# Graph kernel on one core: keep rows in 13 pieces on SyncE's queue, a search in 20 steps, and no matmul bursts inside stage 1

## The chip, the cores and the metric

The kernel runs on one core of a Trainium2 chip. The metric is the device time of one execution in microseconds (us), the median of three runs: 1385.92 us for the kernel before (1382.99 to 1390.29). Each engine has a queue of its own and waits on semaphores; the clock of TensorE (PE) is granted by the chip, and the profile shows it as a share of 2.4 GHz, so that 1.00 is 2.4 GHz and 0.50 is 1.2 GHz.

## The reference

There are 3125 nodes with 32 features and 53,125 edges, sorted by their destination. Two layers, each followed by a layer norm.

```python
x = h[src]; y = h[dst]; c = w_comp[etype]
xb = jnp.einsum('ei,bio->ebo', x, weight)            # 16 bases
msg = jnp.einsum('eb,ebo->eo', c, xb)
x_hat = x @ A1_w.T + A1_b
y_hat = y @ A2_w.T + A2_b + rel_emb[etype]
a = jnp.tanh(jax.nn.relu(jnp.sum(x_hat * y_hat, axis=-1) / scale))
nei = jax.ops.segment_sum(a[:, None] * msg, dst, num_segments=N)
last_e = jax.ops.segment_max(jnp.arange(E, dtype=jnp.int32), dst, num_segments=N)
curr = h[src[last_e]] @ self_loop_weight
h_new = relu(where(in_deg > 0, nei + curr, 0));  x1 = layernorm(h + h_new)
# second layer: segment_sum(weight * (x1[dst] - x1[src]), src), then layernorm
```

## The kernel before, in words

**Ahead of stage 1** the edges are sorted on the chip (up to about 160 us). Tables go to DRAM: src_tab (a node's features and its first projection), type_tab (the edges' types), keep_tab (1 where an edge has the same destination as the one before it, 0 where a segment starts), fill_tab (the second projection of a node, at the first of its edges).

**Stage 1** is the first layer. The edges lie in 4 streams; a group is 128 edges of each, and there are 104 groups. The program goes by slots: in slot t each engine does its part for group t and for the groups around it (`it(1)` is group t + 1, `it(-1)` group t - 1).

- GpSimd (POOL) gathers the source rows, 4 indirect DMAs per group (L650, into one of 4 buffers gx). Group t may be gathered once turn_p1 of group t - 4 is done, which frees its buffer. After each of groups 4 to 18 it also issues one gather of a chunk row (L636), for the search below. When all groups are through it issues 25 gathers curr (L662), then 25 gathers nei (L667) that need all of the stage's sums stored; stage 2 follows from those.
- SyncE (SP) loads types_b (L539) and fill (L544) of group t + 3 and stores the sums of group t - 2 (L549).
- PE, in this order in slot t: rep for bases 0 and 1 (L795), comp of t + 1 (L840), the messages of t - 1 (L809), rep for bases 2 and 3 (L795), the score (L801), then for t + 1 the turned rows (L817), p1 (L823), fill (L828) and rel (L833), and last the turned sums (L851).
- VectorE (DVE): times_x multiplies rep into z, four times (L1256); weigh (L1277) and add_up (L1283) for group t - 1; fill_y (L1261), add_rel (L1267), multiply_y (L1272) for group t + 1. Both scans multiply by keep_all, the keep rows laid over all partitions.
- ScalarE (ACT) makes the one-hot of the types (L946, L949) and copies PSUM.

**keep_all** comes in three parts (8, 32 and 64 groups), 4 DMAs each on ACT's queue (L989), all issued ahead of stage 1.

**The search** for the last source (find_last_src, L1309 to L1314) turns chunk rows into the node of each segment's last edge. It is done in five calls between DVE's slots 4, 5, 11, 15 and 20 and the slots behind them. One call is 5 products, a reduction and two small steps.

**Bursts.** Before stage 1 PE runs 16 matmuls of zeros (128x512, L781) once the first group has been gathered, and the same burst stands between slots at 8, 16, 24, 52 and 76 (warm_up, L874).

**Stage 2** gathers again on POOL (L676) and adds up on PE (L889).

## Time and profile before

| | |
|---|---|
| median of 3 runs | 1385.92 us |
| the profiled execution's own time | 1394.96 us |
| its span, first to last instruction | 1393.2 us |
| mean granted clock of PE over the span | 0.897 |
| busy share of PE, DVE, ACT, POOL | 82%, 76%, 61%, 66% |
| stage 1, first to last gather L650 issued | 164.05 to 748.48 us |
| gathers curr, then nei | from 749.73, from 783.31 us |
| gathers of stage 2 | 822.3 to 1364.1 us |

A busy share is an average over stages with different limits, so the chain of waits and single stretches are read for what bounds a stage. A figure in brackets behind a timeline row is the idle time ahead of it on its engine and what ended it; "issue" is time in which nothing that the profile shows was waited for. "SPq" and "ACTq" are DMA issues.

### The profile page before, as it was taken

To read this page: it belongs to the slowest core of one execution; us is meant where nothing else is said; L and a number is where in the kernel's file an instruction comes from. 1 tells how busy PE (TensorE), PEld (TensorE's weight loads), DVE (VectorE), ACT (ScalarE), POOL (GpSimd) and SP (SyncE) were. 2 spreads that over 40 slices of the span, in tenths; PEclk is the share of its full clock that TensorE was granted. 3 is DMA by queue.
4 is the path that set the end of the run, shared out by engine and by line. 5 is a ranking of instruction groups with operands and counts; after the bars stand their busy time and mean duration, and the time that the engine had idled before them with its cause. 6 is when DMAs were issued, how large, how long until landed. Compare 5 with 4: busy or idle time off the path is not lost.

```text
span 1393.2 us, 34336 instructions
## 1 busy us (share of the span) xinstructions
PE 1141.9 (82%) x11263; PEld 673.6 (48%) x11270; DVE 1060.4 (76%) x2841; ACT 847.7 (61%) x1444; POOL 919.6 (66%) x962
## 2 busy tenths in 40 slices
PE   5995059999999999999997009999999889998995
PEld 2443024544454555555554006666666666666663
DVE  8988526668688878878888347887888778887886
ACT  6872023445466656656664017888888778887883
POOL 3005746676577777777777757777777777777771
PEclk9997555769799999999998559999999999999998
DMA  6502464454455556565554011111111111111110
GB/s 218 123 0 44 82 143 87 94 101 92 79 111 112 110 108 110 110 110 110 111 110 75 16 21 13 14 14 13 14 14 14 13 13 14 14 14 13 14 14 15
DMA packets 214061, 86.84 MB, mean 62 GB/s; under 512 B 188764, under 2 KB 204391, under 8 KB 213700
## 3 DMA queue, kind: packets, MB, share of 16 engines
q0 software_dynamic: 36912, 45.90, 19.2%
q1 hardware_dynamic: 176130, 36.14, 12.9%
q10 hardware_dynamic: 974, 4.23, 1.4%
q8 instruction: 24, 0.39, 0.1%
q14 instruction: 21, 0.17, 0.0%
HBM read 67.07 MB, written 19.13 MB: 62 GB/s over the span
## 4 chain that ended last, share of the span: by engine, by line
POOL 35%; PE 25%; DVE 19%; issue 16%; DMA 3%; DVEq 1%; ACT 0%; POOLq 0%; SPq 0%
POOL gx L676 29%; DVE z L1256 5%; PE ps L809 4%; PE ps L795 3%; PE ps L817 3%; DVE arena L1178 3%; PE ps L801 3%; DVE arena L1179 3%; PE ps L823 3%; PE ps L833 2%; DVE yT L1261 2%; POOL arena L662 2%; PE ps L828 2%; POOL arena L667 2%; DVE valT L1277 1%
## 5 line engine op out<-in xcount | busy, mean ns | idle before, releaser
L889 PE MATMUL ps<-arena 128*128 128x272 bf16 (+2 forms) x3744 | 502.6, 287 | 113.9 <-ACT arena L1014 93.4
L650 POOL DMA_INDIRECT gx<-src_tab,sidx x416 | 395.9, 952 | 171.0 <-issue 120.8
L676 POOL DMA_INDIRECT gx<-x_tab,idx_dst x416 | 411.7, 990 | 139.8 <-issue 132.0
L889 PEld LDWEIGHTS ps<-arena 128*128 128x128 bf16 x3744 | 342.1, 98 | 274.9 <-DVE arena L1391 134.6
L1391 DVE TENSOR_TENSOR arena<-arena 128x1020 bf16<-128x1020 bf16 x416 | 284.5, 684 | 21.7 <-DVE arena L1428 21.4
L1256 DVE TENSOR_TENSOR z<-ps,xsT 128x512 f32<-128x512 f32 x416 | 273.2, 678 | 22.3 <-PE ps L795 15.3
L1011 ACT ACTIVATE arena<-iota_k,arena 128x384 bf16<-128x384 f32 x416 | 230.0, 600 | 1.2 <-PE ps L889 1.2
L1014 ACT ACTIVATE arena<-arena,ones 128x1536 bf16<-128x1536 bf16 x104 | 163.8, 1575 | 3.4
L795 PE MATMUL ps<-compT,rep 48*128 48x512 bf16 x416 | 136.4, 411 | 0.0
L809 PE MATMUL ps<-z,base_w 128*32 128x128 f32 x3328 | 123.1, 293 | 0.5 <-ACT sum_rows L970 0.5
L955 ACT ACTIVATE compT<-ps 48x512 bf16<-48x512 f32 x104 | 61.5, 591 | 95.9 <-PE ps L840 95.9
L946 ACT ACTIVATE type_hot<-types_b,type_neg 86x512 bf16<-86x512 bf16 x104 | 73.8, 710 | 60.3 <-DMA types_b<-type_tab 60.0
L1400 DVE TENSOR_SCALAR arena<-iota_lx,arena 128x340 bf16<-128x340 bf16 x416 | 108.4, 303 | 0.0
L809 PEld LDWEIGHTS ps<-z,base_w 128*32 128x32 f32 x3328 | 91.7, 116 | 27.9 <-issue 22.7
L1261 DVE TENSOR_TENSOR_SCAN yT<-keep_all,yT,ps 128x128 f32<-128x128 f32 (+1 forms) x103 | 49.4, 480 | 72.6 <-PE ps L833 64.9
L1408 DVE TENSOR_TENSOR arena<-gx,w_all 128x136 f32<-128x136 f32 x104 | 31.3, 301 | 91.8 <-DMA gx<-x_tab,idx_dst 91.8
L1005 ACT ACTIVATE arena<-arena 128x136 bf16<-128x136 f32 x104 | 33.0, 317 | 105.0 <-DVE arena L1408 105.0
L629 POOL DMA_INDIRECT fill_tab<-arena,start_u x25 | 25.4, 1017 | 101.4 <-ACT arena L935 94.1
L931 ACT ACTIVATE arena<-ps 128x1424 bf16<-128x1424 f32 x52 | 70.5, 1357 | 21.7 <-PE ps L720 18.3
L801 PE MATMUL ps<-prod,block_ones 128*128 128x128 f32 x208 | 52.1, 335 | 34.3 <-DVE valT L1277 33.1
L949 ACT ACTIVATE type_hot<-type_hot,ones 86x512 bf16<-86x512 bf16 x104 | 75.1, 722 | 3.4
L801 PEld LDWEIGHTS ps<-prod,block_ones 128*128 128x128 f32 x208 | 33.5, 203 | 87.6 <-issue 87.6
(245 smaller groups left out, 1316.4 us busy)
## 6 DMA issues: line engine op xcount, KB each, us to landing
types_b<-type_tab SPq DMA_DIRECT2D x104, 86.0 KB
fill_tab<-arena SPq DMA_DIRECT2D x8, 832.0 KB, 8.7
gx<-src_tab,sidx POOLq DMA_INDIRECT x416
fill<-fill_tab SPq DMA_DIRECT2D x104, 64.0 KB
scan_tab<-sum_rows SPq DMA_DIRECT2D x104, 64.0 KB
gx<-x_tab,idx_dst POOLq DMA_INDIRECT x416
keep_all<-keep_tab ACTq DMA_DIRECT2D x4, 512.0 KB, 15.7
src_tab<-x_sb SPq DMA_DIRECT2D x4, 400.0 KB
```

The lines of the kernel that those rows point to most:

```text
L650: g.indirect_dma_start(gx[b][:, c % STREAMS, :], None, src_tab, bass.IndirectOffsetOnAxis(sidx[:, c:c + 1], 0)).then_inc(gathered[b], 16)
L676: g.indirect_dma_start(g1[b][:, c % GC, :], None, x1_tab, bass.IndirectOffsetOnAxis(idx_dst[:, c:c + 1], 0)).then_inc(gathered1[b], 16)
L795: te.matmul(rep_ps[:, k, :], rep[:, k * P:(k + 1) * P], compT[b][:, :], start=True, stop=True).then_inc(rep_ready, 1)
L801: te.matmul(score_ps, block_ones[:, :], prod[b][:, :], start=True, stop=True).then_inc(score_ready, 1)
L809: m = te.matmul(msg_ps[j * D:(j + 1) * D, :], base_w[:, k, :], z[b][:, k, j * P:(j + 1) * P], start=(k == 0), stop=(k == KT - 1))
L889: m = te.matmul(sums[h], row_hot[b][:, j, h * P:(h + 1) * P], spread[b][:, j, a, 0:cols], start=False, stop=True, skip_group_check=True)
L1011: m = sc.activation(row_hot[b][:, j, :], iota_k[:, :], ACT.Abs, bias=neg_k[:, bass.ds(t * GC + j, 1)])
L1014: sc.activation(row_hot[b][:, :, :], row_hot[b][:, :, :], ACT.Relu, bias=ones[:, 0:1], scale=-1.0).then_inc(hot_ready1, 1)
L1256: v.tensor_tensor(z[b][:, k, :], rep_ps[:, k, :], xsT[b][:, :], ALU.mult).then_inc(z_ready, 1)
L1261: v.tensor_tensor_scan(yT[b][:, :], keep_all[:, bass.ds(t * P, P)], y_ps, zero_col[:, 0:1] if first else yT[1 - b][:, P - 1:P], ALU.mult, ...
L1391: v.tensor_tensor(spread[b][:, j, :, :].rearrange("p a (l f) -> p a l f", f=LW), slot_hot[b][:, j, :].rearrange("p (l f) -> p l f", f=LW). ...
L1400: m = v.tensor_scalar(slot_hot[b][:, j, :], iota_lx[:, :, :].rearrange("p l f -> p (l f)"), lo_all[:, bass.ds(t * GC + j, 1)], None, ALU.i ...
```

## The change

**Keep rows.** The loads of keep_all move from ACT's queue to SP's and are cut into 13 pieces of 8 groups, 4 DMAs each. Piece 0 goes first, piece n after SP's slot n - 1. DVE waits for piece 0 ahead of its slots, for pieces 1 and 2 after slot 6 and for the rest after slot 21.

**First types.** SP no longer holds the first load of types behind the start rows; these are stored between the first load of types and the first load of fill.

**Search.** Each of the five calls is cut into four steps (2, 2 and 1 products; reduction and the small steps), one step in each of slots 4 to 23, behind the fourth times_x and ahead of fill_y.

**Bursts.** The five bursts inside stage 1 are gone, and PE's loop is one from slot 4 to slot 100 where there were six. The burst ahead of stage 1 stays, and waits for the start rows (starts_in) where it waited for the first group's gathers.

```diff
-            bounds = [head, *pauses, GROUPS - 4]
-            for start, stop in zip(bounds, bounds[1:]):
-                if start in pauses:
-                    pauses[start](start)
-                with eng.Fori(start // 4, stop // 4) as i:
+            with eng.Fori(head // 4, GROUPS // 4 - 1) as i:
...
-        KEEP_CUTS = (0, 8 * P, 40 * P, RUN)
+        KEEP_STEP = 8 * P
+        KEEP_FIRST = 3
...
+            def load_keep(n):
+                first = n * KEEP_STEP
+                for q in range(STREAMS):
+                    flat = keep_tab.rearrange("c e -> (c e)")[q * RUN + first:q * RUN + first + KEEP_STEP]
+                    sp.dma_start(keep_all[q * D:(q + 1) * D, first:first + KEEP_STEP],
+                                 flat.rearrange("(a e) -> a e", a=1).to_broadcast([D, KEEP_STEP])
+                                 ).then_inc(keep_in[0 if n == 0 else 1 if n < KEEP_FIRST else 2], 16)
...
+            sp.wait_ge(keep_stored, 16)
+            load_keep(0)
             sp.wait_ge(type_stored, 16)
-            sp.wait_ge(starts_stored, 16 * (STREAMS - 1))
...
                 if has(3):
                     load_types(*it(3))
+                    if is_first(it(3)):
+                        store_starts()
                     load_fill(*it(3))
...
-            slots(sp, slot, -3, GROUPS + 2, 12, {8: load_cut})
+            slots(sp, slot, -3, GROUPS + 2, 12, {n - 1: lambda n=n: more_keep(n) for n in range(1, RUN // KEEP_STEP)})
...
-            pe.wait_ge(gathered[0], 16 * STREAMS)
+            pe.wait_ge(starts_in, 16)
...
-            slots(pe, slot, -1, GROUPS + 2, pauses={t: warm_up for t in (8, 16, 24, 52, 76)})
+            slots(pe, slot, -1, GROUPS + 2)
...
+            FIND_AT = range(4, 4 + 4 * QS)
+
+            def find_last_src(q, part):
+                ss = slice(q * SQ, (q + 1) * SQ)
+                if part == 0:
+                    ve.wait_ge(rows_in[q], 16 * SQ)
+                if part < 3:
+                    for s in range(2 * part, min(2 * part + 2, SQ)):
...
+                else:
+                    link(v.tensor_reduce(key_f[:, ss], keyed[:, :, :], AX, ALU.max))
```

**SP at the start of stage 1.** The names are tiles in memory and tables in DRAM; a digit is a buffer's number. Before:

```order
L522 DMA keep_tab<-arena 104x512
L524 DMA cut_tab<-arena 104x1
L533 DMA fill_tab<-arena 1x32 x3
L539 DMA types_b0<-type_tab 86x4x128
L544 DMA fill0<-fill_tab 128x4x32
L539 DMA types_b1<-type_tab 86x4x128
L544 DMA fill1<-fill_tab 128x4x32
```

And in the changed kernel:

```order
L522 DMA keep_tab<-arena 104x512
L524 DMA cut_tab<-arena 104x1
L530 DMA keep_all<-keep_tab 32x1024 x4
L551 DMA types_b0<-type_tab 86x4x128
L542 DMA fill_tab<-arena 1x32 x3
L556 DMA fill0<-fill_tab 128x4x32
L551 DMA types_b1<-type_tab 86x4x128
L556 DMA fill1<-fill_tab 128x4x32
```

The first piece of keep rows now stands ahead of the types, and the types ahead of the three stores of start rows.

**DVE around slot 4.** Tiles called arena are rows, keyed and the search's small tiles. Before, behind multiply_y of slot 4:

```order
L1272 SCALAR_TENSOR_TENSOR prod<-ps,bias,yr 128x128
L1309 SCALAR_TENSOR_TENSOR arena<-arena,node_id 128x128 x5
L1312 TENSOR_REDUCE arena<-arena 128x5
L1313 CAST arena<-arena 128x5
L1314 TENSOR_SCALAR arena<-arena 128x5
L1256 TENSOR_TENSOR z<-ps,xsT 128x512 x2
```

In the changed kernel, the end of slot 4 and most of slot 5:

```order
L1264 TENSOR_TENSOR z<-ps,xsT 128x512
L1303 SCALAR_TENSOR_TENSOR arena<-arena,node_id 128x128 x2
L1269 SCALAR_TENSOR_TENSOR yT<-keep_all,yT,ps 128x128
L1275 TENSOR_TENSOR yr<-yT,ps 128x128
L1280 SCALAR_TENSOR_TENSOR prod<-ps,bias,yr 128x128
L1264 TENSOR_TENSOR z<-ps,xsT 128x512 x2
L1285 SCALAR_TENSOR_TENSOR valT<-attT,ps 128x128
L1264 TENSOR_TENSOR z<-ps,xsT 128x512
L1291 SCALAR_TENSOR_TENSOR sumT<-keep_all,sumT,valT 128x128
L1264 TENSOR_TENSOR z<-ps,xsT 128x512
L1303 SCALAR_TENSOR_TENSOR arena<-arena,node_id 128x128 x2
```

Where nine instructions in a row stood ahead of the next z, two stand ahead of a scan, slot after slot.

## Rows read from the trace of the kernel before

**Rows 1.** The page: the chain that ended last, shares by engine and by line.

```profile
POOL 35%; PE 25%; DVE 19%; issue 16%; DMA 3%; DVEq 1%; ACT 0%; POOLq 0%; SPq 0%
```

**Rows 2.** Waits of POOL, 160 to 749 us: total us, times, longest.

```profile
POOL gx L650 <- PE ps L823: 50.2, 20, 14.0
```

**Rows 3.** Timeline of POOL: start, us, instruction, idle before it.

```profile
202.80 0.95 POOL L636 DMA_INDIRECT arena<-chunk_tab,last_chunk  x1 [0.30 <-issue]
209.06 0.94 POOL L636 DMA_INDIRECT arena<-chunk_tab,last_chunk  x1 [0.30 <-issue]
...
383.81 0.95 POOL L650 DMA_INDIRECT gx<-src_tab,sidx  x1 [0.30 <-issue]
388.82 0.94 POOL L650 DMA_INDIRECT gx<-src_tab,sidx  x1 [0.30 <-issue]
...
748.48 0.95 POOL L650 DMA_INDIRECT gx<-src_tab,sidx  x1 [0.30 <-issue]
```

**Rows 4.** Timeline of POOL: the first gather of source rows and of nei.

```profile
164.05 0.96 POOL L650 DMA_INDIRECT gx<-src_tab,sidx  x1 [0.30 <-issue]
...
783.31 0.94 POOL L667 DMA_INDIRECT arena<-scan_tab,end_u  x1 [0.30 <-issue]
```

**Rows 5.** The chain at the start of stage 1: start, us, what.

```profile
162.75 6.21 DMA arena<-dst_tab,arena
169.88 9.13 DMA fill_tab<-arena
179.08 14.54 DMA types_b<-type_tab
195.27 0.59 PE ps L840
```

**Rows 6.** PE's messages in the chain: start, us; cold, warm, warm in DVE's loop.

```profile
212.69 1.87 PE ps L809 x32
220.45 1.87 PE ps L809 x32
...
264.03 1.01 PE ps L809 x32
268.53 1.01 PE ps L809 x32
...
446.05 1.05 PE ps L809 x32
465.33 1.05 PE ps L809 x32
```

**Rows 7.** Stretches: length, busy us of PE, PEld, DVE, ACT, POOL, clock, DMA share, GB/s.

```profile
205.00:258.00 53.00, 51.73 (x439) 25.85 (x438) 33.46 (x77) 20.98 (x40) 32.22 (x35) 0.50 0.44 89
...
287.00:288.00 1.00, 1.00 (x13) 0.51 (x11) 0.96 (x2) 0.81 (x2) 0.69 (x2) 0.76 0.32 86
...
758.00:759.00 1.00, 0.98 (x29) 1.00 (x32) 0.00 (x0) 0.00 (x0) 0.69 (x2) 0.78 0.12 14
400.00:700.00 300.00, 279.45 (x4001) 151.77 (x4003) 251.51 (x552) 188.38 (x368) 227.32 (x239) 1.00 0.59 110
```

**Rows 8.** Timeline of PE: its waits ahead of the falls, and one that it held through.

```profile
286.54 0.46 PE L801 MATMUL ps<-prod,block_ones 128*128 128x128 f32 x2 [2.75 <-DVE valT L1277]
...
757.26 0.30 PE L851 MATMUL ps<-ident,sumT 128*128 128x128 f32 x1 [0.46 <-DVE sumT L1283]
758.02 1.47 PE L809 MATMUL ps<-z,base_w 128*32 128x128 f32 x32 [0.46 <-ACT sum_rows L970]
...
723.57 0.46 PE L801 MATMUL ps<-prod,block_ones 128*128 128x128 f32 x2 [0.68 <-DVE valT L1277]
```

**Rows 9.** Timeline of DVE: one call of the search, and its idle time before fill_y.

```profile
282.29 1.39 DVE L1309 SCALAR_TENSOR_TENSOR arena<-arena,node_id 128x128 f32<-128x128 f32 x5
283.71 0.82 DVE L1312 TENSOR_REDUCE arena<-arena 128x5 f32<-128x640 f32 x1
339.71 0.48 DVE L1261 TENSOR_TENSOR_SCAN yT<-keep_all,yT,ps 128x128 f32<-128x128 bf16 x1 [0.42 <-PE ps L833]
```

More of the change, by code:

```diff
@@ L424, in pairs, with slots @@
                     step(2 * i + b, b)
-        def slots(eng, slot, first, last, head=4, extra={}, pauses={}):
+        def slots(eng, slot, first, last, head=4, extra={}):
             def at(t, i, u):
@@ L440, in slots, with is_first @@
             peeled(range(first, head))
-            bounds = [head, *pauses, GROUPS - 4]
-            for start, stop in zip(bounds, bounds[1:]):
-                if start in pauses:
-                    pauses[start](start)
-                with eng.Fori(start // 4, stop // 4) as i:
-                    for u in range(4):
-                        slot(at(4 * i + u, i, u), lambda k: True)
+            with eng.Fori(head // 4, GROUPS // 4 - 1) as i:
+                for u in range(4):
+                    slot(at(4 * i + u, i, u), lambda k: True)
             peeled(range(GROUPS - 4, last))
+        def is_first(step):
+            return isinstance(step[0], int) and step[0] == 0
         sides = []
@@ L869, in slot @@
                     turn_back(*it(-2), has(0), has(-1))
-            def warm_up(t):
-                pe.wait_ge(z_ready, KT * (t - 1) + 1)
-                for i in range(WARM):
-                    te.matmul(rep_ps[:, 0, :], zeros[:, :], zrow[:, :], start=True, stop=True)
-            slots(pe, slot, -1, GROUPS + 2, pauses={t: warm_up for t in (8, 16, 24, 52, 76)})
+            slots(pe, slot, -1, GROUPS + 2)
             for h in range(2):
@@ L984, in _ @@
             act.wait_ge(pool_const, 10)
-            act.wait_ge(keep_stored, 16)
-            for first, last, kept in zip(KEEP_CUTS, KEEP_CUTS[1:], keep_in):
-                for q in range(STREAMS):
-                    flat = keep_tab.rearrange("c e -> (c e)")[q * RUN + first:q * RUN + last]
-                    act.dma_start(keep_all[q * D:(q + 1) * D, first:last],
-                                  flat.rearrange("(a e) -> a e", a=1).to_broadcast([D, last - first])).then_inc(kept, 16)
             slots(act, slot, -2, GROUPS + 2)
@@ L1285, in add_up @@
                                      ).then_inc(sum_ready, 1)
+            FIND_AT = range(4, 4 + 4 * QS)
[5 more added lines that the diff above has]
+                    for s in range(2 * part, min(2 * part + 2, SQ)):
+                        m = v.scalar_tensor_tensor(keyed[:, s, :], rows[:, ss.start + s, 0:P], node_id[:, ss.start + s:ss.start + s + 1],
+                                                   rows[:, ss.start + s, P:2 * P], ALU.is_equal, ALU.mult)
+                    if part == 2:
+                        link(m)
+                else:
+                    link(v.tensor_reduce(key_f[:, ss], keyed[:, :, :], AX, ALU.max))
+                    link(v.tensor_copy(key_u[:, ss], key_f[:, ss]))
+                    v.tensor_scalar(last_src[:, ss], key_u[:, ss], KEY - 1, None, ALU.bitwise_and).then_inc(last_src_ready, 1)
             def slot(it, has):
@@ L1295, in slot, with wait_keep @@
                 if has(-1):
[L1296 removed]
+                    add_up(*it(-1), is_first(it(-1)))
                 if has(0):
                     times_x(*it(0), 3)
+                    if isinstance(it(0)[0], int) and it(0)[0] in FIND_AT:
+                        find_last_src(*divmod(it(0)[0] - FIND_AT[0], 4))
                 if has(1):
[L1300 removed]
+                    fill_y(*it(1), is_first(it(1)))
                     add_rel(*it(1))
                     multiply_y(*it(1))
[L1304 to L1327 removed]
+            ve.wait_ge(keep_in[0], 16 * STREAMS)
+            def wait_keep(n, pieces):
+                ve.wait_ge(keep_in[n], 16 * STREAMS * pieces)
+            slots(ve, slot, -1, GROUPS + 1, 24, {6: lambda: wait_keep(1, KEEP_FIRST - 1),
+                                                 21: lambda: wait_keep(2, RUN // KEEP_STEP - KEEP_FIRST)})
             for i in range(2):
```

35 lines of the change are left out of this document (10 added, 25 removed).

## The prediction

> **What bounds the kernel now.** I read the chain of waits first. POOL has the largest share, and nearly all of it is the descriptors of indirect DMAs [rows 1]. In stage 1 I therefore asked what POOL waits for, and then looked at its timeline. Between 160 and 749 us it waits 20 times for PE's p1 (L823), which frees the buffer of gathers: 50.2 us in all, the longest 14.0 [rows 2]. Everything else is issue at a fixed pace. Four gathers take 5.01 us (383.81 to 388.82), so one takes 1.2525 us, and a group with a chunk row behind it takes five of them, 6.26 us (202.80 to 209.06) [rows 3]. What follows stage 1 hangs on POOL too: curr is issued right behind the last source gather, nei behind curr, stage 2 behind nei [rows 3, 4]. So what POOL does not wait in stage 1 comes off the whole time, as long as the sums are stored when nei begins.
>
> POOL's waits have two causes. One is the late start: the first types land at 179.08 + 14.54 = 193.6 us and PE begins at 195.27 [rows 5]. The other is PE's clock. Its slot takes 7.76 us at 1.2 GHz (212.69 to 220.45), 4.50 at 2.4 GHz (264.03 to 268.53), and 19.28 / 4 = 4.82 once DVE is in its loop (446.05 to 465.33) [rows 6]. A cold slot is slower than POOL's 5.01 or 6.26, a warm one faster than either. PE is cold from 205 to 258 us, while it is busy for 51.73 of 53 us, and warm in all of 400 to 700 [rows 7].
>
> **The change, part by part.** *Start.* The keep rows ran ahead of the types on the DMA engines and made them land 14.5 us after issue; now one piece of 13 goes ahead. The start rows arrive at 162.75 + 6.21 = 169.0 us, as before. Then come three stores and the fill. The store took 9.13 us beside the keep rows [rows 5], which is the upper bound; the shortest step of that chain, 6.21 us for a gather, is the nearest other row, and without the keep rows it should be no more. The first slot starts between about 175 and 181 us instead of 195, so the 14.0 us wait shrinks to nothing or to a microsecond or two: POOL's four buffers last it until 164.05 + 16 x 1.2525 = 184.1 us [rows 3, 4].
>
> *Keep rows on SP.* 48 DMAs are added in SP's slots -1 to 11, four a slot. SP's queue waits for PE and ACT in every slot, so it has room, but the loads stand in it ahead of the next types and fill. ACT loses 12 issues. Cost on the path: 0 if SP stays 2 groups ahead; I allow up to 2 us. DVE's wait for the rest comes ahead of slot 22 and the last piece is issued at slot 11, ten slots earlier.
>
> *Search.* A call costs DVE 1.39 + 0.82 us and two small steps, and PE waited 2.75 us behind it [rows 8, 9]. Cut up, two products cost about 0.55 us and the last step about 1.3. They stand ahead of fill_y, where DVE is idle for 0.42 us anyway [rows 9]. So 15 of the 20 steps cost a slot some 0.1 us, and five cost 0.9: 6 us over 20 slots, on a slot of 4.5 where POOL gives one each 6.26. Hidden by POOL's pace; uncovered it would be those 6 us.
>
> *Bursts.* Those at 8, 16 and 24 gave the clock back after falls. Those at 52 and 76 found it at 1.00 [rows 7] and cost PE about 3.4 us each, which POOL's pace hides. Removing all five is worth nothing by itself, and takes away the only thing that was seen to raise the clock inside this stage.
>
> *The sum.* With the clock up throughout, POOL never waits: of 50.2 us the 20 x 0.30 us are its own issue time, so 44.2 us go [rows 2, 3]. By the count: 431 gathers (416 and 15 chunk rows), the last one starting at 164.05 + 430 x 1.2525 = 702.6 us instead of 748.48 gives 45.9 [rows 3, 4]. I take 44.2 and give 1.5 back for the start and SP. PE ends some 15 us behind POOL's last source gather, inside the 34 us that curr takes (749.7 to 783.31) [rows 4]. The profiled execution took 1394.96 us, 9 us above the median; the gain is a difference and is taken from the median: 1385.9 - 42.7 = 1343 us.
>
> **The term that decides: does the clock hold?** Once warm, PE (4.5 us a slot) is faster than POOL, whose lead is at most three groups, some 15 us. From about slot 6 to slot 18 POOL gives a group per 6.26 us, so PE waits some 1.7 us in each slot, in one piece ahead of the turned rows (L817). The trace has no such wait at a warm clock. Below it lies 0.68 us, at which the clock held; above it 2.75 us, behind which it fell (0.76 over 287 to 288 us). Against holding speaks the end of the stage: there it fell at 758 to 759 us after no wait longer than 0.46 us, though PE had only odd pieces of work left between them [rows 7, 8]. The length alone does not decide, since 1.7 us lies midway between 0.68 and 2.75. What stands around the wait does: a full slot's work, 4.5 us, on both sides of it, where the fall at 287 us had a wait more than half as long again, and the one at 758 us a row of short ones with little between them. I take it that it holds, and keep both ends.
>
> The Trainium skill bears on this: "TensorE: Matmul & The Clock Gate", Part 4, says that transposes do not count as PE being busy in the same way as other matmuls. The work right behind the new wait is transposes, so by that page the stretch counts as emptier than it looks and a fall is likelier. No row here separates the two.
>
> **Rivals.** *A, slower: the clock falls and stays down.* PE waits at POOL's pace, the clock falls near slot 7 (or is lost already between the burst and the first slots), and nothing raises it again. For it: 53 us of a nearly full PE at 1.2 GHz without a rise [rows 7]. Price: messages of group 1 start 20 us earlier, at 192.7; 102 more slots at 7.76 us bring the last ones to 984, less about 3 for the short last slots, and 7 us later the sums are stored: 988 where nei began at 783.31, that is +205 and 1591 us if never warm; seven warm slots give back about 20: 1571. It decides where the chip does not stand a 1.7 us wait per slot.
>
> *B, partly cold.* The clock is lost once, later, or comes back by itself. A cold slot costs POOL 7.76 - 5.01 = 2.75 us once its lead of 15 us is rebuilt, so (44.2 + 15) / 2.75 = 21 cold slots eat the gain; half the stage, 52 slots, gives 1342 + 143 - 15 = 1470 us.
> The Trainium skill's same page, Part 1 ("What's actually happening"), says that the throttled state is the default and activity releases it. By that rule a full PE would soon be warm again after any fall and rival A could not last; the trace disagrees for this stage's mix of matmuls.
>
> *C, no change:* something else holds POOL or the start (SP late with types by its added loads, 48 issues), and it gives back the 42 us. Against it: POOL waits for nothing but L823 [rows 2].
>
> **How the numbers follow.** Clock holds: 0.62, at 1337 to 1352 us (the 45.9 us and a run's spread of 4 us below, the uncovered 6 us and 2 us above). B: 0.13, of which a third still faster. C: 0.04. A: 0.21. What a measurement of this kernel can tell from no change is about 0.5%, 7 us. Faster: 0.62 + 0.04 = 0.66; within 0.5%: 0.04; slower: 0.30. The range leaves out A: 1337 to 1500 us; the likeliest case alone is 1337 to 1352.
>
> **What would show it.** Right: a clock of 1.00 from the first slots to the end of stage 1, no wait of POOL for p1 over 0.3 us, the last source gather near 704 us, PE waiting about 1.7 us for gathers at L817 in slots 6 to 18, first slot near 175 us. Wrong: the clock at 0.50 from about 210 us and slots of 7.76 us (A); types or fill later than the gathers (C).

## The result and the profile after

| | median, us | lowest to highest | runs |
|---|---|---|---|
| kernel before, same chip | 1389.2 | 1382.99 to 1392.55 | 5 |
| changed kernel | 1370.7 | 1361.01 to 1408.44 | 5 |

The ratio is 0.9854, 95% interval 0.9819 to 0.9888: the change makes the kernel 1.5% faster, some 19 us, where 43 were forecast. The ratio leaves out executions more than 1.5% above the fastest, and the profiled one (1408.44 us, span 1406.6) is the longest of the five, so what its trace shows is the mechanism at its dearest.

First the cause of the spread. These are the five times with the granted clock of the whole span (1.00 is 2.4 GHz throughout, 0.50 is 1.2):

```
1408.44 at 0.854   1374.31 at 0.883   1370.70 at 0.889   1369.07 at 0.892   1361.01 at 0.898
```

The time follows the clock in all five. The windows of the changed kernel show where it is lost (columns: stretch, its length, busy us of PE, PEld, DVE, ACT, POOL, clock, DMA share, GB/s); they answer to [rows 7]:

```profile
180.00:371.00 191.00, 187.78 (x1565) 92.25 (x1566) 117.02 (x263) 77.12 (x148) 111.79 (x119) 0.50 0.49 101
371.00:668.00 297.00, 274.21 (x3993) 149.24 (x3991) 251.47 (x551) 188.96 (x369) 224.20 (x236) 1.00 0.60 110
668.00:750.00 82.00, 82.00 (x691) 40.74 (x691) 46.44 (x99) 32.77 (x64) 49.12 (x52) 0.50 0.44 82
```

PE is at 1.2 GHz for 191 + 82 = 273 us of stage 1, against 75 + 27 + 20 = 122 us before (185 to 260, 288 to 315, 346 to 366). It is busy for 187.78 of 191 us and for all 82 of 82 meanwhile: a full engine at half its clock.

The chain at the start of stage 1 (start, us, what) answers to [rows 5]:

```profile
163.03 6.90 DMA arena<-dst_tab,arena
169.95 2.56 SPq L542
172.84 3.91 DMA fill_tab<-arena
176.77 0.41 SPq L556
177.23 4.45 DMA types_b<-type_tab
181.70 0.73 ACT type_hot L960
...
189.33 1.87 PE ps L828 x32
196.68 1.87 PE ps L828 x32
```

A store of start rows takes 3.91 us and not 9.13, a load of types 4.45 and not 14.54. The first messages stand at 189.33; before they stood at 205.34, 16.0 us later. The next follow 7.35 us behind, and from there on a slot takes 7.76 us as in [rows 6]: these are cold slots. The clock was lost at 180 us, between the burst and the first messages. Three waits stand there, in PE's timeline (start, us, what, in brackets the idle time before it):

```profile
176.91 0.38 PE L859 MATMUL ps<-type_hot,comp_p 86*48 86x512 bf16 x1 [1.79 <-ACT type_hot L963]
178.84 0.33 PE L847 MATMUL ps<-ident,fill 128*128 128x128 f32 x1 [0.61 <-DMA fill<-fill_tab]
183.22 0.62 PE L859 MATMUL ps<-type_hot,comp_p 86*48 86x512 bf16 x1 [3.25 <-ACT type_hot L963]
```

The third is the second group's types: their load stands on SP behind the start rows and the first fill, was issued at 177.23, and PE had run out of work by 180. The clock fell at 179.9, behind the first two and just as the third began.

The second fall comes behind the first wait for a gather:

```profile
664.36 0.46 PE L820 MATMUL ps<-prod,block_ones 128*128 128x128 f32 x2 [0.22 <-DVE valT L1285]
665.77 0.66 PE L836 MATMUL ps<-ident,gx 128*128 128x128 f32 x4 [0.96 <-DMA gx<-src_tab,sidx]
668.60 1.94 PE L828 MATMUL ps<-z,base_w 128*32 128x128 f32 x32
```

The messages at 662.52 took 1.08 us, those at 668.60 take 1.94: the clock went at 668.0. Why was there no such wait for 290 us, and then one? A warm slot takes PE about 4.8 us and POOL gives a group every 5.01. POOL came out of the cold stretch with its buffers full, some 15 us ahead. At 0.2 us a slot that lead lasts about 70 slots; there were 62 between 371 and 668 us.

What this costs can be read from POOL's waits (us in total, times, longest) and its last source gather, as in [rows 2, 3]:

```profile
POOL gx L669 <- PE ps L842: 71.7, 33, 3.4
```

```profile
764.81 0.95 POOL L669 DMA_INDIRECT gx<-src_tab,sidx  x1 [0.30 <-issue]
```

The forecast's count gave 702.6 us for a POOL that never waits. 71.7 us less 33 x 0.30 us of its own issue are 61.8, and 702.6 + 61.8 = 764.4, measured 764.81. All but six of the 33 waits stand in the two cold stretches; two of 2.53 us stand right behind them, and the four others are of 0.30. So the gap between the forecast's count and this execution, in the last source gather of stage 1, is PE's clock, to half a microsecond.

### The profile page after: what moved, and what is told of

It reads as the page before. It is cut to its first block, busy times and chain, and to the rows that moved or that the text cites. A ratio compares the mean times of both kernels' runs of the same rounds, so it can differ in the third digit from the quotient of the medians.

```text
span 1406.6 us, 34244 instructions
## 1 busy us (share of the span) xinstructions
PE 1189.3 (85%) x11190; PEld 694.1 (49%) x11190; DVE 1063.9 (76%) x2841; ACT 847.9 (60%) x1444; POOL 916.1 (65%) x962
## 4 chain that ended last, share of the span: by engine, by line
POOL 35%; PE 29%; DVE 16%; issue 15%; DMA 2%; DVEq 1%; ACT 1%; SPq 0%; POOLq 0%
POOL gx L695 29%; PE ps L828 6%; PE ps L814 5%; PE ps L836 4%; DVE z L1264 4%; PE ps L820 3%; DVE arena L1186 3%; POOL gx L669 3%; DVE arena L1187 3%; PE ps L842 3%; PE ps L852 2%; PE ps L847 2%; PE ps L859 2%; POOL arena L686 2%; DVE yT L1269 1%
## 5 line engine op out<-in xcount | busy, mean ns | idle before, releaser
L814 PE MATMUL ps<-compT,rep 48*128 48x512 bf16 x416 | 155.3, 461 | 0.0
L828 PE MATMUL ps<-z,base_w 128*32 128x128 f32 x3328 | 142.9, 325 | 0.5 <-ACT sum_rows L984 0.5
L828 PEld LDWEIGHTS ps<-z,base_w 128*32 128x32 f32 x3328 | 105.1, 130 | 34.9 <-issue 26.2
L984 ACT ACTIVATE sum_rows<-ps 128x128 f32<-128x128 f32 x104 | 28.9, 278 | 86.1 <-PE ps L870 83.9
L820 PEld LDWEIGHTS ps<-prod,block_ones 128*128 128x128 f32 x208 | 38.2, 230 | 85.2 <-issue 85.2
L974 ACT ACTIVATE xsT<-ps 128x512 f32<-128x512 f32 x104 | 62.1, 597 | 29.3 <-PE ps L836 27.9
```

Of the source, the lines that this page charges most:

```text
L814: te.matmul(rep_ps[:, k, :], rep[:, k * P:(k + 1) * P], compT[b][:, :], start=True, stop=True).then_inc(rep_ready, 1)
L820: te.matmul(score_ps, block_ones[:, :], prod[b][:, :], start=True, stop=True).then_inc(score_ready, 1)
L828: m = te.matmul(msg_ps[j * D:(j + 1) * D, :], base_w[:, k, :], z[b][:, k, j * P:(j + 1) * P], start=(k == 0), stop=(k == KT - 1))
```

## The experiments

Three causes were open: the clock (how it is lost, how it comes back), the start, and the search. "Before" is the kernel before on the same chip in the same session. Cold time is that of stage 1 in the profiled execution, from the first burst to the last source gather; where the stage ended cold (847, 867 and 594 us) it runs on to the return of the clock, some 98 us later.

| kernel | median, us (range, runs) | before | ratio (95%) | cold, us |
|---|---|---|---|---|
| changed, once more | 1400.1 (1368.9 to 1446.7, 4) | 1388.2 | | 205 |
| before, no bursts | 1425.3 (1412.6 to 1502.8, 4) | 1388.2 | | 201 |
| changed, five bursts | 1364.8 (1359.2 to 1376.8, 4) | 1388.2 | 0.981 (0.9748 to 0.9872) | 106 |
| changed, types ahead | 1369.1 (1361.6 to 1445.8, 4) | 1388.2 | 0.9842 (0.9753 to 0.993) | 137 |
| changed, one burst | 1595.3 (1492.5 to 1598.6, 6) | 1391.3 | | 847 |
| changed, filler 1 | 1353.0 (1351.2 to 1360.5, 6) | 1391.3 | 0.9744 (0.9716 to 0.9771) | 61 |
| changed, filler 2 | 1355.3 (1351.2 to 1357.0, 5) | 1391.3 | 0.9738 (0.9715 to 0.976) | 17 |
| changed, filler 2, types ahead | 1354.5 (1349.8 to 1361.6, 6) | 1391.3 | 0.9743 (0.9715 to 0.977) | 14 |
| changed, DVE pad | 1405.6 (1362.6 to 1599.1, 6) | 1389.7 | | 867 |
| before, filler 1 for the bursts | 1398.5 (1376.5 to 1412.3, 12) | 1389.7 | 0.9999 (0.9952 to 1.0046) | 147 |
| changed, filler 1, types ahead | 1349.8 (1343.0 to 1354.8, 6) | 1389.7 | 0.9739 (0.9692 to 0.9786) | 38 |
| changed, filler 1, old search | 1368.0 (1357.1 to 1386.8, 6) | 1389.7 | 0.985 (0.9796 to 0.9903) | 147 |
| changed, filler to slot 23 | 1470.1 (1360.7 to 1545.7, 4) | 1393.1 | | 594 |
| changed, filler from slot 24 | 1400.5 (1391.3 to 1405.5, 10) | 1393.1 | 1.0038 (1.0015 to 1.0061) | 219 |
| changed, filler 2 then 1, types ahead | 1349.8 (1347.0 to 1351.3, 4) | 1393.1 | 0.9677 (0.966 to 0.9693) | 21 |
| changed, filler 1, old start | 1350.8 (1348.2 to 1358.2, 4) | 1393.1 | 0.9707 (0.9672 to 0.9741) | 31 |
| before, keep rows in pieces | 1358.9 (1355.7 to 1381.5, 6) | 1389.4 | 0.977 (0.9744 to 0.9795) | 126 |
| before, search in steps | 1371.7 (1360.2 to 1384.8, 6) | 1389.4 | 0.986 (0.9814 to 0.9906) | 58 |

### The bursts

**The changed kernel once more**, unchanged.

> The changed kernel once more, for a second profile. Pace theory: PE is faster than POOL at 2.4 GHz (4.82 us a slot against 5.01 a group) and slower at 1.2 GHz (7.76), so the clock is lost near 180 us at the wait for the second types, comes back by itself after some 10 to 25 cold slots, and is lost again once PE first waits for a gather. Time about 1361 to 1375 us. Chance theory: the fall at 668 us in the first profile has nothing to do with the gather, and a second profile shows no wait of PE for a gather ahead of a fall.

Four executions in another session: 1368.9 to 1446.7 us, clock 0.897 to 0.83; their median lies above that of the kernel before. In its trace PE was cold from 180 to 385 us and fell again at 756.7, behind a wait of 1.36 us for a gather. Between 655 and 736 us it held through five such waits, of 0.82, 0.79, 0.85, 0.69 and 0.65 us; the longest of them and the one behind which it fell:

```profile
695.71 0.66 PE L836 MATMUL ps<-ident,gx 128*128 128x128 f32 x4 [0.85 <-DMA gx<-src_tab,sidx]
...
756.34 0.82 PE L836 MATMUL ps<-ident,gx 128*128 128x128 f32 x4 [1.36 <-DMA gx<-src_tab,sidx]
```

Over all nine executions of the changed kernel the median is 1374.3 us; the gain is that of the executions with little cold time, and some have none.

**The kernel before without its five bursts:**

```
-            slots(pe, slot, -1, GROUPS + 2, pauses={t: warm_up for t in (8, 16, 24, 52, 76)})
+            slots(pe, slot, -1, GROUPS + 2)
```

> The kernel before without the five bursts inside stage 1, all else as it was. If bursts are what gave the kernel before its warm slots: cold from 195 us on until the clock comes back by itself; each cold slot costs 2.75 us, so 20 to 30 more cold slots than before give 1389 + 40 to 80 = 1430 to 1470 us. If the clock comes back by itself about as soon as the bursts raise it, the time is within 10 us of 1389, and the removal of the bursts is not what the change paid for.

37 us slower (1425.3 against 1388.2), cold to 264 and again from 284 to 410 us. All four executions lie above the seven of the kernel before (1381.2 to 1394.3); the two shortest, 1412.6 and 1413.3, by some 25 us. The bursts were worth that much there.

**The changed kernel with the five bursts put back:**

```
-            slots(pe, slot, -1, GROUPS + 2)
+            slots(pe, slot, -1, GROUPS + 2, pauses={t: warm_up for t in (8, 16, 24, 52, 76)})
```

> The changed kernel with the five bursts put back at 8, 16, 24, 52 and 76. Pace theory: the burst at 8 warms PE, which then outruns POOL in the stretch with chunk rows (6.26 us a group), waits for gathers and loses the clock again before 16; the burst at 24 leaves it warm on a full lead, and those at 52 and 76 give POOL 3.4 us each, so that the lead lasts to the end. Fewer cold slots than the changed kernel: 1350 to 1360 us. If the bursts were only a cost: the changed kernel's time plus some us, 1370 to 1385.

1364.8 us, and what matters more, all four between 1359 and 1377, where the nine without bursts reach from 1361 to 1447: the shortest are alike, and the long ones are missing. The clock came back in slot 8 (244 us), was lost at 261, came back in slot 16 (306 us) and held to the end. PE waited for no gather.

**One burst alone, in slot 8** (`pauses={8: warm_up}`).

> The changed kernel with one burst of 16 matmuls of zeros, in slot 8. With all five the clock was back in slot 8 (244 us), fell at 261 and came back in slot 16. Theory (the bursts are what brings the clock back; nothing else does so soon): back at about 244 us, lost again soon after in most executions, so most of the cold stretch stays: between the changed kernel's 1371 and the 1365 with five bursts. Rival (one return is enough): warm from 244 us to the end of stage 1, 1345 us or less.

The largest surprise of the study, and neither theory had it: 1595 us, five of six executions between 1586 and 1599. The clock came back at 243 us, fell at 260, and then:

```profile
260.00:1045.00 785.00, 728.78 (x6082) 358.79 (x6084) 440.28 (x972) 295.20 (x578) 404.39 (x425) 0.50 0.36 67
```

No return in 785 us. The forecast's rival A, at 1571 to 1591 us, is what this kernel, one burst away from the changed one, does. So a cold stretch does not end by itself as a matter of course. It did so after 191 and 205 us in the two traces of the changed kernel, and the mean clock of its nine executions (0.830 to 0.898, against 0.712 here) says that it did in all of them; why it does there and not here stays open.

The fall at 260 us has a cause that the change itself brought. In the chain (start, us, what) the load of types stands on SP's queue behind four loads of keep rows (L534) and takes 4.98 us; ScalarE waits 3.04 us for it, and PE 2.07 us for ScalarE:

```profile
250.45 0.50 SPq L534
...
252.40 1.35 SPq L540
253.79 4.98 DMA types_b<-type_tab
258.80 0.73 ACT type_hot L969
```

```profile
260.58 0.45 PE L874 MATMUL ps<-ident,sumT 128*128 128x128 f32 x1 [2.07 <-ACT attT L988]
```

The same wait, 2.79 us long, stands at the fall at 261 us with five bursts; there the burst in slot 16 brought the clock back.

### The types

**The second half's types ahead of the start rows:**

```
-                    load_types(*it(3))
                     if is_first(it(3)):
+                        load_types(*it(3))
+                        load_types(*it(4))
                         store_starts()
+                    elif not isinstance(it(3)[0], int) or it(3)[0] != 1:
+                        load_types(*it(3))
```

> The changed kernel with the types of group 1 loaded ahead of the start rows as well. If the wait of 3.25 us for them (the second look-up) is what loses the clock at 180 us, it is warm into slot 5 or so; then PE reaches POOL's pace of 6.26 us a group and loses it there, near 205 us. That shifts the cold stretch and changes the time by less than 10 us (1360 to 1375). If PE holds the clock at POOL's pace, as my prediction said, the whole stage is warm and the time is 1342 to 1350 us.

1369.1 us, no better than the changed kernel. The wait for types of 3.25 us went, and another took its place:

```profile
181.08 0.33 PE L850 MATMUL ps<-ident,fill 128*128 128x128 f32 x1 [3.60 <-DMA fill<-fill_tab]
```

The clock fell at 182 us all the same, came back at 230, and then fell behind waits for gathers: 0.94 us (fell at 315.5) and 0.62 us with 0.32 ahead of it (fell at 452.0).

### A filler in each slot

In the traces so far PE lost the clock late in the stage whenever it had used up POOL's lead. One matmul of zeros more per slot, 0.2 us when warm, takes PE from 4.8 to about POOL's 5.01 us:

```
                     sum_score(*it(0))
+                    fill_up(*it(0))
...
+            def fill_up(t, b, half):
+                pe.wait_ge(z_ready, KT * t + 1)
+                for i in range(1):
+                    te.matmul(rep_ps[:, 0, :], zeros[:, :], zrow[:, :], start=True, stop=True)
```

> The changed kernel with one matmul of zeros more in each slot of stage 1, between the score and the turn of x. Theory (the engines' pace): a PE at 2.4 GHz takes 4.8 us for a slot and POOL 5.01, so PE uses up POOL's lead, waits 0.6 to 1.4 us for a gather, and the clock falls. One more matmul (0.2 us at 2.4 GHz) brings PE to POOL's pace: no waits for gathers over 0.5 us, cold time in stage 1 well under the 191 to 205 us plus 82 of the changed kernel, profiled span about 1345 to 1360. Rival (only more work): the extra matmul sits in a PE that has no time to spare, 96 slots by 0.2 us warm and 0.4 us cold, and the clock falls and returns as before: 1385 to 1410 us.

> As with one matmul of zeros, but with two in each slot. Theory (the engines' pace): warm PE needs about 5.2 us for a slot, more than POOL's 5.01, and never waits for a gather once POOL leads; clock at 1.0 from its return to the end of stage 1; the price against one matmul is 0.2 us in the some 75 slots behind POOL's slow groups, 15 us: 1360 us. Rival (only more work): 1400 to 1430 us, with the same falls as in the changed kernel.

> Two matmuls of zeros in each slot, and the second half's types asked for ahead of the start rows. With the types ahead alone the clock fell at 182 us, came back at 230, and fell again behind waits for gathers at 315 and 452. Theory (the engines' pace): those two later falls vanish, one cold stretch from 182 us is left; 1345 to 1365 us. Rival (only more work): falls as in the kernel with the types ahead, 1369 plus 20 to 40 us.

1353.0, 1355.3 and 1354.5 us: 15 to 18 us below the changed kernel, and all 17 executions within 12 us of each other. Adding useless work to an engine that is 98% busy in a third of the stage made the kernel faster. With one:

```profile
181.00:228.00 47.00, 43.94 (x354) 21.83 (x359) 24.90 (x53) 19.53 (x36) 30.75 (x34) 0.50 0.56 120
269.00:727.00 458.00, 420.74 (x5936) 232.92 (x6020) 382.20 (x852) 276.74 (x542) 346.95 (x365) 1.00 0.57 107
```

The cold stretch ends at 228 us instead of 371. The clock falls once more, from 256 to 269 us, behind a wait of 1.55 us for types that stand behind keep rows, and then holds for 458 us. POOL's waits for PE fall from 33 to 4:

```profile
POOL gx L669 <- PE ps L842: 7.4, 4, 2.3
```

Two effects are in this: the clock returns sooner, and PE no longer outruns POOL. Three kernels were to part them.

**A pad on DVE:** an addition that takes DVE 0.29 us in each slot, but no work for PE.

```
+                v.tensor_tensor(pad[:, :], attT[b][:, :], attT[b][:, :], ALU.add)
                 v.scalar_tensor_tensor(valT[b][:, :], attT[b][:, :], 0.0, msg_ps, ALU.max, ALU.mult).then_inc(val_ready, 1)
```

> The changed kernel with one more DVE addition (128x128 f32, into a tile that nobody reads) in each slot, ahead of the weighing on which PE's next score waits; PE gets no more work. It tells apart why one matmul more per slot held the clock. Theory (the engines' pace): what counts is that PE no longer outruns POOL; DVE's loop grows from 4.8 to about 5.0 us, PE stands that much longer for DVE, in waits of 0.5 to 0.7 us that were held all along, and not for gathers: the late falls at 668 or 757 us vanish, the first cold stretch may stay as it is (nothing here returns the clock): 1350 to 1372 us. Rival (more work for PE): a PE with more idle time in each slot falls as often or oftener: 1371 us or more, with falls in 370 to 740 us.

1362.6 to 1599.1 us; in the profiled one the clock never returned:

```profile
181.00:1048.00 867.00, 809.74 (x6760) 398.31 (x6761) 505.84 (x1186) 328.92 (x641) 455.87 (x481) 0.50 0.39 72
```

The five other executions have a mean clock of 0.839 to 0.916 and 1362.6 to 1438.6 us, so there it did come back. Delay alone does not bring it back reliably; with the extra PE work no execution of a kernel with the filler in every slot took longer than 1412.3 us. Whether the pad would have held the clock once warm this trace can't show, as there is no warm stretch in it.

**The filler only in slots 0 to 23, or only from 24 on:**

```
+            fillers = [1]
...
+            slots(pe, slot, -1, GROUPS + 2, pauses={24: lambda: fillers.__setitem__(0, 0)})
```

> The changed kernel with one matmul of zeros per slot in slots 0 to 23 only, none behind. Which half of the help counts? Theory A (more PE work brings the clock back; once it is held, POOL-paced slots keep it mostly): back at 190 to 270 us as with the matmul in every slot, then warm to about 670 us or the end, since a lone wait for a gather of about 1 us late costs some slots only: 1350 to 1360 us. Theory B (pace: the matmul must be there all along): back early, but lost again behind waits for gathers of 0.6 to 1.4 us between 400 and 740 us, and then cold for long: 1365 to 1450 us with a wide spread.

> The changed kernel with the matmul of zeros only from slot 24 on. Theory A (return): cold from 181 us to slot 24 at 370 us as in the changed kernel, then back within a few slots and never lost: 24 cold slots remain, some 1370 us, but without the spread to 1447. Theory B (pace): the same to slot 24, no waits for gathers over 0.6 us behind it; no fall before 735 us; 1360 to 1370 us. Both fail if the clock falls between 400 and 700 us.

Early only: 1360.7 to 1545.7 us. The clock was back at 226 us as with the filler throughout, held (but for 253 to 260) to slot 41, and fell at 406.5:

```profile
405.13 0.66 PE L840 MATMUL ps<-ident,gx 128*128 128x128 f32 x4 [0.87 <-DMA gx<-src_tab,sidx]
408.54 1.72 PE L832 MATMUL ps<-z,base_w 128*32 128x128 f32 x28
```

```profile
407.00:949.00 542.00, 486.34 (x4060) 239.37 (x4060) 300.13 (x669) 197.94 (x389) 288.95 (x303) 0.50 0.35 64
```

A wait of 0.87 us for a gather, then 542 us at 1.2 GHz. Theory A is out: the help is needed all along, though one execution of the four (1360.7 us) did without. Late only: ten executions within 1391 to 1406 us. The clock came back at 398 us, three slots into the filler, and fell no more before the gathers ended; the price is the cold start, 219 us. (The estimate of 1360 to 1370 us left out that POOL stands for each of those 28 slots.)

### What start and search are worth once the clock holds

**The kernel before with the filler for its bursts.**

> The kernel before with its five bursts taken out and one matmul of zeros in each slot in their place; start, keep rows and search stay as they were. Against the changed kernel with the same matmul (1353 us) it shows what start, keep rows and search are worth when the clock is held in both. Theory (forecast's terms): 14 to 18 us for the start and 0 to 4 for the rest, so 1367 to 1375 us, well under the kernel before (1391). Rival (the matmul alone is the gain, and the change's own parts are worth nothing): 1353 us.

1398.5 us, 45 us above the changed kernel with the same filler, and no better than before. Its trace has five falls behind waits of 2.71 to 2.75 us, one for each call of the whole search, each back within 35 us. So the other parts of the change carry far more than the 14 to 22 us that the theory gave them; the filler needs them. The next two kernels take them apart.

**The changed kernel with filler and the search whole again, between DVE's slots:**

```
-                    if isinstance(it(0)[0], int) and it(0)[0] in FIND_AT:
-                        find_last_src(*divmod(it(0)[0] - FIND_AT[0], 4))
...
+                    for part in range(4):
+                        find_last_src({4: 0, 5: 1, 11: 2, 15: 3, 20: 4}[t], part)
```

> The changed kernel with one matmul of zeros in each slot and the search for the last source as before, whole and between the slots 4, 5, 11, 15 and 20 of DVE. With the clock held it prices the split of the search. Theory (forecast's term): both forms lie in the time in which POOL's groups are slow, so 1353 us within 3 us. Rival (a search of 6 us between two slots stops PE for 4 us or more, and the clock falls): cold stretches after slots 11, 15 or 20, 1358 to 1375 us.

15 us slower (1368.0), cold four times more after the start: 221 to 242, 259 to 300, 306 to 324, 337 to 375 us. Three of the four stand behind a search; the one at 259 stands behind 1.97 us for types behind keep rows. The first of them in PE's timeline:

```profile
217.94 0.60 PE L814 MATMUL ps<-compT,rep 48*128 48x512 bf16 x2
221.30 0.77 PE L820 MATMUL ps<-prod,block_ones 128*128 128x128 f32 x2 [2.75 <-DVE valT L1291]
```

The same 2.75 us as in [rows 8]. The search's direct cost is hidden; the clock that it loses is not.

**The changed kernel with filler and the start's order as before** (start rows ahead of all types, first burst behind the first gathers):

```
-                    load_types(*it(3))
                     if is_first(it(3)):
                         store_starts()
+                    load_types(*it(3))
...
-            pe.wait_ge(starts_in, 16)
+            pe.wait_ge(gathered[0], 16 * STREAMS)
```

> The changed kernel with one matmul of zeros per slot and the old order at the start: start rows stored ahead of all types, the first burst behind the first gathers. It prices the start with the search in steps. Theory (forecast's term): first messages 16 us later, as much on the end: 1353 plus 14 to 18, 1367 to 1371 us. Rival (POOL's slow groups 4 to 18 let PE catch up, so only POOL's own 14 us wait counts and the cold slots of both are hidden): 1360 us or less.

1350.8 us: not 14 to 18 us slower, but as fast as any. The order of the types, to which the diff gives a function of its own, brings nothing. With the old order the first messages came at 185.71 us, 3.6 us *sooner* than in the changed kernel, and the clock held from the burst to 213 us: the burst ends at 179.4 and the first slots follow it closely, where in the changed kernel it ends at 175.1 and PE stands for types.

This trace also has the wait on which the forecast hung, at a warm clock and about as long as it had reckoned, for a gather in the stretch where POOL has five to a group:

```profile
261.29 0.66 PE L836 MATMUL ps<-ident,gx 128*128 128x128 f32 x4 [1.65 <-DMA gx<-src_tab,sidx]
...
280.37 0.70 PE L836 MATMUL ps<-ident,gx 128*128 128x128 f32 x4 [1.79 <-DMA gx<-src_tab,sidx]
```

Both times the clock fell, at 263.8 and 280.9 us.

What, then, brought the start forward by 16 us? **The kernel before with the keep rows alone changed** (13 pieces on SP's queue instead of 3 cuts on ACT's):

```
+            sp.wait_ge(keep_stored, 16)
+            load_keep(0)
             sp.wait_ge(starts_in, 16)
...
-            slots(sp, slot, -3, GROUPS + 2, 12, {8: load_cut})
+            slots(sp, slot, -3, GROUPS + 2, 12, {n - 1: lambda n=n: more_keep(n) for n in range(1, RUN // KEEP_STEP)})
```

> The kernel before with one part of the change alone: the keep rows in 13 pieces on SyncE's queue, the first ahead of the start rows. Bursts, order of the types and whole search stay. Theory (the keep rows are the start): 3.3 MB of keep rows no longer fill the DMA engines at 170 to 190 us, the first types land some 4 us after their issue instead of 14.5, first messages at 186 to 192 us instead of 205, 7 to 15 us less in the end: 1376 to 1384 us. Rival (forecast's split of the terms, the order of the types is what brings the start): 1387 to 1391 us, no difference.

1358.9 us, 2.3% under the kernel before: this one part alone beats the whole change. Its chain at the start:

```profile
163.07 7.13 DMA arena<-dst_tab,arena
170.80 3.03 DMA fill_tab<-arena
173.89 0.26 SPq L550
174.19 2.03 SPq L555
176.25 5.93 DMA types_b<-type_tab
...
189.84 1.87 PE ps L825 x32
```

The windows from 170 to 190 us say why, first of the kernel before and then of the changed one (last two numbers: share of the 16 DMA engines, GB/s):

```profile
170.00:190.00 20.00, 5.61 (x15) 2.08 (x16) 0.00 (x0) 0.00 (x0) 10.47 (x12) 0.59 0.99 212
```

```profile
170.00:190.00 20.00, 14.36 (x93) 5.99 (x97) 5.66 (x12) 7.35 (x13) 15.12 (x17) 0.67 0.55 117
```

Before, the keep rows (4 DMAs of 512 KB, 4 of 256 and 4 of 64) filled the DMA engines to 0.99; types and fill, issued on another queue, stood among them. The trace is that of the longest execution (1381.5 us): its first messages stand 15.5 us earlier than before, its last source gather (739.70) 8.8 us earlier. The rest of the 30 us is clock, as far as the times show it: five of the six executions had 0.916 to 0.923, and the kernel before 0.897 to 0.904 in nine of its eleven. Why the clock lasts longer here, no run shows. Not all of it is gain: the trace has a wait of 2.83 us for types behind the keep rows and a fall at 262 us, and neither stands in the trace of the kernel before. The Trainium skill, "DMA: Bandwidth & Descriptors", section "Issuing engines are not separate DMA queues", has it that DMAs of all issuing engines run on the same 16 DMA engines and interleave; the trace agrees, with 14.54 us for a load of types on SP's queue beside keep rows on ACT's, and 4.45 or 5.93 without them.

**The kernel before with the search alone in steps.**

> The kernel before with one part of the change alone: the search for the last source in 20 steps, the bursts, the keep rows and the start as before. Theory (a whole search costs the clock): the falls at 288, 315 and 346 to 366 us, behind the searches of slots 11, 15 and 20, are fewer, the clock holds from the burst in slot 8 or 16 on: 1365 to 1380 us. Rival (forecast's term, the search is hidden in both forms): 1387 to 1392 us.

1371.7 us, 18 us less. The falls behind the searches are gone, and the clock held from 242 to 590 us; there it fell behind a wait of 0.85 us for a gather and the burst in slot 76 brought it back at 601.

### The best version

**Filler 1, types ahead:**

> The changed kernel with one matmul of zeros in each slot and the second half's types asked for ahead of the start rows. Theory: no cold stretch of more than some 20 us, POOL waits under 5 us: last source gather at 703 to 708 us, 1343 to 1350 us. Rival (the start's cold slots are covered by POOL's slow groups): no gain on 1353 us.

**Two matmuls of zeros in slots 0 to 23, one behind, types ahead:**

> Two matmuls of zeros per slot in slots 0 to 23 (POOL's groups take 6.26 us there, so PE has the time), one behind, and the second half's types ahead. Theory: the clock is back within 20 us of its loss at 182 us and stays, last source gather at 703 to 706 us: 1341 to 1349 us, with a narrower spread than one matmul throughout (1343 to 1355). Rival (the start is already covered): 1350 us, no gain on it.

Both have a median of 1349.8 us. The second is the fastest against the kernel before on its chip (0.9677, 0.966 to 0.9693) and the steadiest, four executions within 4.3 us:

```profile
283.00:720.00 437.00, 403.73 (x5693) 220.66 (x5692) 360.07 (x803) 263.17 (x514) 330.89 (x349) 1.00 0.56 107
```

```profile
POOL gx L676 <- PE ps L849: 2.1, 7, 0.3
```

```profile
704.68 0.95 POOL L676 DMA_INDIRECT gx<-src_tab,sidx  x1 [0.31 <-issue]
```

Here POOL waits for nobody, seven times its own 0.30 us, and its last source gather starts at 704.68.

## Why the prediction was wrong

The forecast was 1343 us and the measured time is 1370.7, a gain of 19 us for 43. The direction holds, and so does the range of 1337 to 1500 us, but only because rival B's case is in it; the likeliest case, 1337 to 1352, missed. The step that failed is the deciding one, that the clock holds, and three smaller ones went with it.

**What bounds the kernel: right.** POOL's pace does. In the last kernel above POOL issues without a wait, its last source gather stands 2.1 us from the counted 702.6, and the kernel gains 1393.1 - 1349.8 = 43.3 us where the sum had 42.7. The sum was a sound price for "POOL never waits". It was not a price for this change.

**The deciding term, "the clock holds": failed, twice over.** At 0.62 it carried the forecast. The changed kernel was cold for 273 us of the stage. The working was wrong too: it had PE wait 1.7 us for POOL in slots 6 to 18. No such waits came in the changed kernel. PE starts 25 us behind the first gather (189.33 against 164.32) with POOL's buffers full, and even warm it gains only some 1.4 us a slot on POOL's 6.26. The waits behind which the clock fell come from elsewhere: types or fill at the start (1.79 and 0.61 us ahead of the fall in the changed kernel, 3.60 with the types ahead), the whole search (2.75), types behind keep rows, and later, once PE's 0.2 us a slot have used up POOL's lead, single waits for a gather.

The assumption that a wait of 1.7 us is held failed where it was met: of the waits of a warm PE for a gather, in all traces, every one from 1.36 us up (1.36, 1.51, 1.65, 1.79) was followed by a fall. Below that the length does not decide: falls followed waits of 0.62, 0.85, 0.87, 0.89, 0.94, 0.96 and 1.03 us, while ten waits of 0.77 to 1.10 were held, three of them (0.79, 0.82, 0.85) in the changed kernel itself and one of 1.00 in the kernel before with the search in steps.

**Bursts, "removing all five is worth nothing by itself": failed.** 1425.3 against 1388.2 us in the kernel before. In the changed one the median of nine is 1374.3 against 1364.8 with the bursts; that difference is within the spread, and what they take away is the executions of 1396 to 1447 us. The half-sentence behind it, that the only thing seen to raise the clock goes with them, was the right one and should have had the greater weight. The bursts at 52 and 76 found a warm clock in the profiled execution; in the kernel with the search in steps it was the one at 76 that ended a fall. A profile of one execution does not show what a safeguard is for.

**Start: right in size, wrong in its cause.** Starts in at 169.9 us (forecast 169.0), store 3.91 (at most 6.21), first slot 176.9 (175 to 181), first messages 16.0 us sooner (rival A's count had 20). But the forecast put this on one piece of the keep rows going ahead *and* the types' order. The keep rows alone are the gain, up to 30 us with what follows for the clock; the order of the types is worth nothing, and it parted the burst from the first slots.

**Keep rows on SP, "0 to 2 us": the clock was left out.** The forecast said that the loads stand ahead of the next types, and named late types as a sign of rival C. Ten of the profiled kernels with the pieces have a PE that was at 2.4 GHz and waits, between 208 and 264 us, 1.14 to 2.83 us for types issued behind four of these loads. In nine of them the clock fell there; in the tenth, with two fillers, it was held through two such waits, of 1.45 and 1.99 us. In the traces of the changed kernel PE is cold in those slots, which hides it. No kernel with the keep rows on ACT's queue has such a wait once warm. No run moved the pieces to another queue, so what they would give there stays open.

**Search, "hidden by POOL's pace": failed.** Its 6 us are hidden. What was not priced is the clock: the row with a fall behind 2.75 us stood in [rows 8], and was used as a bound for another wait instead of as the cost of this one. 15 us with the filler, 18 us in the kernel before.

**Rival B, partly cold (0.13), is what happened.** The loss between the burst and the first slots stood in rival A's brackets. B's price of a cold slot, 2.75 us, fits only where POOL's group takes 5.01 us; behind the 15 chunk rows it takes 6.26, and a cold slot costs 7.76 - 6.26 = 1.50. The changed kernel had 24 + 11 = 35 cold slots: B's rule gives 35 x 2.75 - 15 = 81 us of waits, less 15 x 1.25 some 62, and 61.8 were measured. Between the executions of 1368.9 us (clock 0.897) and 1396.5 (0.873) the cold time, twice the missing clock times the span, grows from 282 to 355 us: 27.6 us for 73, or 0.38 us a cold microsecond; 2.75 / 7.76 is 0.35. B had 0.13 because a return by itself had not been seen. Rival A (0.21) did not occur in the nine executions of the changed kernel, but is there with one burst, and in one execution of six with the DVE pad.

**The rule quoted.** "TensorE: Matmul & The Clock Gate" in the Trainium skill, Part 1, has activity releasing the throttle, by which a full PE would soon be warm. The forecast said that the trace disagrees for this mix; it does, with 187.78 of 191 us busy and cold, and 82.00 of 82. With one matmul more in the slot, the rule does hold: in the slots of stage 1 the clock was back within 3 to 48 us of each fall while the filler was in force, and with the filler from slot 24 on, three slots behind its first. Part 4 of the same page, that transposes do not count in the same way as other matmuls, would fit such a difference; no run here changed transposes alone.

## What to carry to other kernels

Where an engine with a gated clock feeds on a producer that is only a little slower, being faster is no gain: it uses up the lead, waits once, and may run at half its clock for hundreds of microseconds. Match it to the producer's pace, with real work or a filler, and count every wait of about a microsecond as a possible loss of the clock, not as its own length. Here such waits were held about as often as not, and those for a gather from 1.36 us up never. And before a gain at the start is put on an order of issues, look at the share of the DMA engines in that window: here a bulk load on another queue was the whole of it. Cut into pieces on the queue of the small loads, it delayed these in turn.

## What the runs showed that was not expected

- The nine returns of the clock in cold slots without burst or filler (five traces) all came at one place of the slot, 3.53 to 3.73 us behind the start of the messages. With a filler they came at 6.1 to 7.1 us behind it (later only in two slots with a whole search), and within six slots of the fall, or of the filler's start.
- Nearly the same kernel can return after 48 us, after 205, or not within 867. What decides this between executions stays open, as does whether the filler holds a warm clock by its work or only by sparing PE the waits for gathers: the kernel with the filler early lost the clock by such a wait in slot 41, 17 slots after the filler was gone, and the DVE pad that should have told had no warm stretch.
- With two fillers in force a wait of 1.03 us for a gather was followed by a fall (275.8 us), and the clock was back 7 us later. A fall is cheap if something brings the clock back; without it the same fall cost 542 us.
